# A Mamba and mixture-of-experts layer on eight cores: first-chunk decays in one run, 128-column spreads, no bias products

**Profile.** One profiled execution on the slowest core, in us unless ns is written; L12 is line 12 of the kernel. 1 busy time (PEld: TensorE's weight loads), 2 busy tenths in 40 slices (PEclk: granted clock), 3 DMA queues, 4 the chain that ended last, 5 costly groups with the idle time before them and its releaser, 6 DMA issues.

```text
span 136.3 us, 2647 instructions; the slowest of 8 cores (133.8 to 136.3 us)
## 1 busy us (share of the span) xinstructions
PE 118.3 (87%) x810; PEld 101.2 (74%) x810; DVE 93.0 (68%) x240; ACT 100.7 (74%) x335; POOL 85.0 (62%) x135
## 2 busy tenths in 40 slices
PE   0327999999948989999989989998999989999980
PEld 0216856756437469998969889998989969999980
DVE  3473585499676858996979999978999544342253
ACT  3565898899997349998667899778999615638931
POOL 6108999988596766999635899890899700530000
PEclk9999999999995599999999999999999999999999
DMA  2580277107995880000620000000000000000000
GB/s 64 92 187 2 50 275 270 66 10 138 299 296 206 278 325 2 0 5 0 191 117 7 2 0 0 19 5 0 0 0 5 22 0 0 5 5 0 0 19 19
DMA packets 6470, 10.16 MB, mean 75 GB/s; under 512 B 1536, under 2 KB 3256, under 8 KB 6456
## 3 DMA queue, kind: packets, MB, share of 16 engines
q1 hardware_dynamic: 5768, 9.85, 23.8%
q10 hardware_dynamic: 688, 0.15, 0.5%
HBM read 9.70 MB, written 0.29 MB: 73 GB/s over the span
## 4 chain that ended last, share of the span: by engine, by line
PE 59%; ACT 15%; DVE 10%; issue 5%; POOL 5%; DMA 2%; SPq 1%; DVEq 0%; POOLq 0%; ACTq 0%
PE hpsum L988 13%; PE opsum L1004 12%; ACT aring L674 5%; PE hpsum L828 5%; PE ypsum L910 5%; PE vb L886 4%; PE hpsum L802 3%; PE ypsum L1004 3%; PE vb L988 3%; ACT hb L726 2%; POOL pring L572 2%; DMA rows<-in_L_attn_conv_b 2%; DVE vb L1149 2%; DVE hst L1162 2%; PE work L935 1%
## 5 line engine op out<-in xcount | busy, mean ns | idle before, releaser
L572 POOL TENSOR_TENSOR pring<-hst,cb 128x512 f32<-128x512 f32 x32 | 40.7, 1274 | 4.9 <-DVE hst L1162 3.6
L674 ACT ACTIVATE aring<-delta,Amat 128x127 f32<-128x127 f32 x128 | 41.1, 397 | 0.1
L1162 DVE TENSOR_TENSOR_SCAN hst<-aring,vb 128x512 f32<-128x512 f32 x32 | 38.8, 1213 | 1.2 <-ACT aring L674 1.2
L726 ACT ACTIVATE hb<-hpsum,b_cols 128x128 f32<-128x128 f32 x108 | 30.5, 373 | 3.0 <-PE hpsum L988 2.3
L1004 PE MATMUL opsum<-w,hb 128*128 128x128 f32 x224 | 30.1, 277 | 0.4 <-DVE acc L1221 0.3
L988 PE MATMUL hpsum<-xft,w 128*128 128x128 f32 x224 | 29.6, 278 | 0.0
L1004 PEld LDWEIGHTS opsum<-w,hb 128*128 128x128 f32 x224 | 27.2, 191 | 1.1 <-issue 0.7
L988 PEld LDWEIGHTS hpsum<-xft,w 128*128 128x128 f32 x224 | 27.0, 192 | 0.5 <-issue 0.2
L1149 DVE TENSOR_TENSOR vb<-du,vb 128x512 f32<-128x512 f32 x32 | 21.9, 687 | 4.8 <-PE vb L886 3.7
L910 PE MATMUL ypsum<-ident,pring 128*128 128x128 f32 x92 | 15.3, 277 | 1.9 <-POOL pring L572 1.6
L886 PE MATMUL vb<-xd,pick 88*128 88x256 f32 x64 | 16.6, 349 | 0.3 <-DVE hst L1162 0.3
(11 more groups left out here) (150 smaller groups left out, 161.0 us busy)
## 6 DMA issues: line engine op xcount, KB each, us to landing
cb<-c_dram SPq DMA_DIRECT2D x8, 512.0 KB, 6.3
w<-in_L_ffn_W SPq DMA_DIRECT2D x2, 1024.0 KB, 9.2
conv_raw<-in_L_attn_conv_w SPq DMA_DIRECT2D x1, 512.0 KB, 5.4
out_x<-xo SPq DMA_DIRECT2D x4, 64.0 KB, 1.6
xs<-in_L_attn_x SPq DMA_DIRECT2D x1, 192.0 KB, 2.9
win<-in_L_attn_W_in ACTq DMA_DIRECT2D x1, 128.0 KB, 2.3
wz<-in_L_attn_W_in SPq DMA_DIRECT2D x1, 128.0 KB, 5.6
wout<-in_L_attn_W_out SPq DMA_DIRECT2D x1, 128.0 KB
```

The costliest lines, as they stand in the source:

```text
L572: pool.tensor_tensor(pring[:, i % RP, :, :, :], hst[:, 2 * p:2 * p + 2, :, :], cb[:, c % CBUF, 2 * p:2 * p + 2, :].unsqueeze(2).broadcast_ ...
L674: act.activation(aring[:, i % RA, s, h, 1:P], delta[:, h, c * P + 1:(c + 1) * P], ACT.Exp, scale=Amat[:, h, n:n + 1]).then_inc(exp_done, 1)
L726: last = act.activation(hb[:, i % HID, f, :], hidden_bank(c, e)[:, f * P:(f + 1) * P], ACT.Relu, bias=b1_cols[:, u:u + 1])
L1162: dve.tensor_tensor_scan(hst[:, 2 * p:2 * p + 2, :, :].rearrange("p s h t -> p (s h t)"), aring[:, i % RA, :, :, :].rearrange("p s h t -> ...
```

**Old kernel.**

| what | us |
|---|---|
| median of 3 runs | 137.98 (137.84 to 138.5) |
| the profiled execution, its own time | 138.06 |
| its span on the slowest core (core 1) | 136.3 |
| spans of all cores | 133.8 to 136.3 |
| PE busy, core 1 | 118.3 (87%) |
| ScalarE (ACT) busy | 100.7 (74%) |
| VectorE (DVE) busy | 93.0 (68%) |
| GpSimd (POOL) busy | 85.0 (62%) |

**Reference program.**

```python
def mamba(xn):                                  # one batch of 512 tokens
    xi, z = split(xn @ W_in)                    # 2 x 256
    xc = silu(depthwise_conv4(xi) + conv_b)
    dt_lo, B, C = split(xc @ W_xp, [8, 24])     # 8, 16, 16 columns
    delta = softplus(dt_lo @ W_dt + dt_bias)
    A = -exp(A_log)
    for t in tokens:
        h = h * exp(delta[t][:, None] * A) + (delta[t] * xc[t])[:, None] * B[t]
        y[t] = h @ C[t]
    y = (y + xc * D_skip) * silu(z)
    return y @ W_out
x = x + layernorm(mamba(layernorm(layernorm(x)) * g + b) + layernorm(x))
f = layernorm(x)
w = softmax over the two largest of f @ W_router + b_router
x = x + layernorm(sum_e w[e] * (relu(f @ W1[e] + b1[e]) @ W2[e] + b2[e]))
```

**Modification.**

1. `LEAD[0]` goes from 4 to 7 and the silus from step 2 to step 4: all 32 decays of chunk 0 come ahead of the silus. The silus' end and the softplus (step 10) then have no decay between them.
2. ScalarE, not VectorE, copies the projection's rows of chunks 1 to 3 (`xdc`), between the silus and the softplus table.
3. A spread has 128 columns, not 256 (the same row for both halves); `drive` reads it twice by a broadcast.
4. The bias products of `b1` on TensorE, their tiles, their two loads and the GpSimd work that made their operands (`chunk_selection`, `split_b1`) go; every relu adds the bias on ScalarE. One product of this kind was in use (chunk 2, expert 6).
5. The convolution of the later chunks is issued in four parts of two taps (steps 0, 9, 10, 12) rather than two of four (steps 3, 5).
6. The loads of `conv_b` and `A_log` change queues. All tables of steps have new values.

```diff
-PREPARE = {'pe_conv0': 3, 'pe_conv1': 5, 'pe_gate0': 0, 'act_silu': 2, 'pe_gate1': 6,
- 'pe_xdbl': 8, 'dve_xdbl': 17, 'pe_dt': 17, 'act_soft': 14}
-LEAD = {0: 4, 1: 3, 2: 2, 3: 1}
-DECAY = {1: 23, 2: 58, 3: 90}
+PREPARE = {'pe_conv0': 0, 'pe_conv1': 9, 'pe_conv2': 10, 'pe_conv3': 12, 'pe_gate0': 4,
+ 'act_silu': 4, 'pe_gate1': 16, 'pe_xdbl': 16, 'dve_xdbl': 25, 'pe_dt': 21, 'act_soft': 10}
+LEAD = {0: 7, 1: 3, 2: 2, 3: 1}
+DECAY = {1: 10, 2: 58, 3: 93}
...
@@ sync
-            sp.dma_start(rows[CBC:CBC + NH, :], conv_b.rearrange("(h p) -> h p", p=P)).then_inc(rows_loaded, 16)
+            sp.dma_start(Amat[:, :, :], A_log.rearrange("(h p) n -> p h n", p=P)).then_inc(alog_loaded, 16)
...
-            sp.wait_ge(b1_zeroed, 1)
-            sp.dma_start(b1_raw[0:FC, :, :], b1.rearrange("e (f p) -> f e p", p=P)).then_inc(b1_loaded, 16)
-            sp.dma_start(b1_raw[B1_LOW:BR, :, :], b1.rearrange("e (f p) -> f e p", p=P)).then_inc(b1_loaded, 16)
@@ gpsimd
-            pool.memset(b1_raw[:, :, :], 0.0).then_inc(b1_zeroed, 1)
...
             skip_weights()
-            chunk_selection()
-            split_b1()
@@ scalar
+            act.dma_start(rows[CBC:CBC + NH, :], conv_b.rearrange("(h p) -> h p", p=P)).then_inc(rows_loaded, 16)
...
+                act.wait_ge(xd_filled, 2)
+                act.activation(xdc[:, group(1)], work[0:C_ROW + NST, 0:REST], ACT.Copy).then_inc(xdc_ready, 1)
                 act.preload_act_table_set(SOFTPLUS_TABLES)
@@ tensor, spread_b
-                    last = pe.matmul(vb[i % VB][:, s, :, :], pick[:, n:n + 1].broadcast_to([XR, P]),
-                                     xd[:, span(c)].unsqueeze(1).broadcast_to([XR, NH, P]), start=True, stop=True)
+                    last = pe.matmul(vb[i % VB][:, s, NH - 1, :], pick[:, n:n + 1].broadcast_to([XR, P]), xd[:, span(c)],
+                                     start=True, stop=True)
@@ vector, drive
-                dve.tensor_tensor(v, du[:, :, span(c)].unsqueeze(1).broadcast_to([P, 2, NH, P]), v, ALU.mult).then_inc(drive_done, 1)
+                dve.tensor_tensor(v, du[:, :, span(c)].unsqueeze(1).broadcast_to([P, 2, NH, P]),
+                                  v[:, :, NH - 1, :].unsqueeze(2).broadcast_to([P, 2, NH, P]), ALU.mult).then_inc(drive_done, 1)
```

More of the change, by code:

```diff
@@ L16 @@
 EXP_LN_TABLES, SILU_TABLES, SOFTPLUS_TABLES = "natural_log_exp_and_others", "silu_and_others", "softplus"
-WARM = [0, 0, 0, 0, 0, 0, 0, 0]
-KEEP = {4: 1,
- 6: 3,
+KEEP = {5: 1,
+ 6: 1,
+ 7: 1,
  10: 2,
[L23 to L29, removed]
+ 16: 3,
+ 17: 2,
+ 18: 3,
+ 19: 1,
  20: 1,
- 25: 1,
- 26: 2,
- 37: 2,
+ 28: 1,
+ 29: 2,
+ 37: 3,
  39: 1,
- 41: 2,
- 42: 3,
- 44: 3,
+ 40: 6,
+ 41: 4,
+ 42: 1,
+ 43: 6,
+ 44: 2,
  45: 3,
[L39 to L42, removed]
+ 46: 6,
+ 47: 4,
+ 50: 3,
+ 51: 1,
  52: 4,
- 54: 5,
- 55: 1,
+ 53: 1,
+ 54: 1,
  57: 2,
- 58: 6,
- 59: 1}
+ 59: 6}
 DT_ROW, C_ROW, LOW_ROW = 0, 32, 64
-B1_LOW = 32
 STEPS = 32
[L57 to L65, removed]
-LEAD = {0: 4, 1: 3, 2: 2, 3: 1}
-DECAY = {1: 23, 2: 58, 3: 90}
-TURN_B1 = {'pe': 31, 'act': 36}
-STEP_INPUT = {1: 27, 2: 43, 3: 32}
-POOL_ADDS = {0: [1, 1, 1, 0, 1, 0, 0, 0],
[3 rows of a table removed]
-ACT_BIAS = {0: [1, 1, 1, 1, 1, 1, 1, 1],
[3 rows of a table removed]
[L79 to L82, removed]
-     'pe_out': 5,
[L84 to L88, removed]
+PREPARE = {'pe_conv0': 0,
+ 'pe_conv1': 9,
+ 'pe_conv2': 10,
+ 'pe_conv3': 12,
+ 'pe_gate0': 4,
+ 'act_silu': 4,
+ 'pe_gate1': 16,
+ 'pe_xdbl': 16,
+ 'dve_xdbl': 25,
+ 'pe_dt': 21,
+ 'act_soft': 10}
+LEAD = {0: 7, 1: 3, 2: 2, 3: 1}
+DECAY = {1: 10, 2: 58, 3: 93}
+TURN_B1 = {'pe': 28, 'act': 32}
+STEP_INPUT = {1: 24, 2: 35, 3: 36}
+POOL_ADDS = {0: [1, 1, 0, 0, 0, 0, 0, 0],
[3 rows of a table added]
+BEHIND = {0: {'pe_sum': 3,
+     'gate': 4,
+     'pe_turn_y': 5,
+     'act_turn_y': 2,
+     'pe_out': 5,
+     'resid': 6,
+     'act_rs1': 5,
+     'x1': 11,
+     'act_rs2': 6,
+     'xf': 11,
      'pe_turn_f': 8,
@@ L91 @@
      'pe_router': 8,
-     'top_two': 10,
+     'top_two': 11,
      'pool_top': 14,
-     'act_route': 13,
+     'act_route': 12,
      'pool_mask': 14,
-     'softmax': 15,
+     'softmax': 14,
      'pool_weights': 15,
-     'pool_shift': 12,
+     'pool_shift': 13,
      'pe_wr': 16,
-     'act_wr': 18,
-     'pe_b2': 18,
-     'act_b2': 21},
+     'act_wr': 15,
+     'pe_b2': 19,
+     'act_b2': 24},
  1: {'pe_sum': 1,
-     'gate': 2,
+     'gate': 5,
      'pe_turn_y': 2,
-     'act_turn_y': 5,
+     'act_turn_y': 6,
      'pe_out': 3,
@@ L110 @@
      'x1': 6,
-     'act_rs2': 10,
+     'act_rs2': 9,
      'xf': 9,
      'pe_turn_f': 8,
-     'act_turn_f': 10,
-     'pe_router': 8,
+     'act_turn_f': 9,
+     'pe_router': 11,
      'top_two': 10,
-     'pool_top': 10,
-     'act_route': 12,
+     'pool_top': 11,
+     'act_route': 13,
      'pool_mask': 11,
[L120 to L126, removed]
- 2: {'pe_sum': 1,
[L128 to L135, removed]
+     'softmax': 14,
+     'pool_weights': 15,
+     'pool_shift': 33,
+     'pe_wr': 17,
+     'act_wr': 17,
+     'pe_b2': 18,
+     'act_b2': 21},
+ 2: {'pe_sum': 1,
+     'gate': 4,
+     'pe_turn_y': 4,
+     'act_turn_y': 5,
+     'pe_out': 6,
+     'resid': 6,
+     'act_rs1': 7,
+     'x1': 6,
+     'act_rs2': 8,
      'xf': 9,
      'pe_turn_f': 9,
-     'act_turn_f': 7,
-     'pe_router': 9,
-     'top_two': 11,
+     'act_turn_f': 8,
+     'pe_router': 10,
+     'top_two': 10,
      'pool_top': 8,
@@ L143 @@
      'pool_mask': 8,
-     'softmax': 14,
-     'pool_weights': 12,
-     'pool_shift': 18,
+     'softmax': 15,
+     'pool_weights': 14,
+     'pool_shift': 24,
      'pe_wr': 16,
@@ L149 @@
      'pe_b2': 18,
[L150 to L155, removed]
-     'resid': 4,
[L157 to L177, removed]
[3 rows of a table removed]
-HIDDEN = {0: [12, 19, 20, 23, 27, 35, 36, 43],
[3 rows of a table removed]
-LAYER2 = {0: [16, 25, 30, 32, 35, 39, 40, 45],
[3 rows of a table removed]
-EXPERT = {0: [22, 29, 30, 36, 38, 41, 44, 48],
[3 rows of a table removed]
-OUTPUT = {0: 62, 1: 58, 2: 82, 3: 66}
+     'act_b2': 20},
+ 3: {'pe_sum': 0,
+     'gate': 4,
+     'pe_turn_y': 0,
+     'act_turn_y': 0,
+     'pe_out': 1,
+     'resid': 4,
+     'act_rs1': 3,
+     'x1': 10,
+     'act_rs2': 8,
+     'xf': 12,
+     'pe_turn_f': 9,
+     'act_turn_f': 14,
+     'pe_router': 16,
+     'top_two': 17,
+     'pool_top': 15,
+     'act_route': 24,
+     'pool_mask': 23,
+     'softmax': 30,
+     'pool_weights': 23,
+     'pool_shift': 18,
+     'pe_wr': 37,
+     'act_wr': 34,
+     'pe_b2': 43,
+     'act_b2': 44}}
+LAYER1 = {0: [8, 13, 13, 16, 21, 29, 34, 38],
[3 rows of a table added]
+HIDDEN = {0: [12, 14, 14, 26, 32, 35, 39, 42],
[3 rows of a table added]
+LAYER2 = {0: [15, 23, 28, 30, 35, 37, 43, 46],
[3 rows of a table added]
+EXPERT = {0: [25, 29, 32, 37, 38, 40, 44, 49],
[3 rows of a table added]
+OUTPUT = {0: 58, 1: 62, 2: 86, 3: 71}
 TAIL_STEPS = 72
-BIAS_FIRST = 5
 def mamba_moe_kernel(nc, x, ln_g, ln_b, W_in, conv_w, conv_b, W_xp, W_dt, dt_bias, A_log, D_skip,
@@ L212, in mamba_moe_kernel @@
     XR = LOW_ROW + RANK + NST
-    BR = B1_LOW + FC
     PAD = TAPS - 1
@@ L253, in mamba_moe_kernel @@
         brb = sb("brb", [P, E])
[L254 to L257, removed]
         ident = sb("ident", [P, P])
@@ L324, in mamba_moe_kernel @@
         w1_loaded, w2_loaded = [sem("w1_loaded0"), sem("w1_loaded1")], [sem("w2_loaded0"), sem("w2_loaded1")]
-        b1_loaded, ffn_loaded = sem("b1_loaded"), sem("ffn_loaded")
+        ffn_loaded = sem("ffn_loaded")
         zeroed, ident_zeroed, consts, ring_zeroed = sem("zeroed"), sem("ident_zeroed"), sem("consts"), sem("ring_zeroed")
-        b1_zeroed, chunk_zeroed, chunk_set, chunk_made = (sem("b1_zeroed"), sem("chunk_zeroed"), sem("chunk_set"),
-                                                          sem("chunk_made"))
-        b1_high, b1_made = sem("b1_high"), sem("b1_made")
         cols_turned, cols_copied = sem("cols_turned"), sem("cols_copied")
@@ L334, in mamba_moe_kernel @@
                                                         sem("w_folded"), sem("wxp_made"))
-        diag_made, pad_zeroed, idle_zeroed, idle_filled, ones_made = (
-            sem("diag_made"), sem("pad_zeroed"), sem("idle_zeroed"), sem("idle_filled"), sem("ones_made"))
+        diag_made, pad_zeroed, idle_zeroed, ones_made = (sem("diag_made"), sem("pad_zeroed"), sem("idle_zeroed"), sem("ones_made"))
         norm, rs_ready, xn_ready, xh_ready = sem("norm"), sem("rs_ready"), sem("xn_ready"), sem("xh_ready")
@@ L500, in skip_weights @@
                 last.then_inc(diag_made, 1)
[L502 to L520, removed]
             def step_input(c):
@@ L610, in _ @@
             act.dma_start(win[:, :], W_in[:, 0:DI]).then_inc(win_loaded, 16)
+            act.dma_start(rows[CBC:CBC + NH, :], conv_b.rearrange("(h p) -> h p", p=P)).then_inc(rows_loaded, 16)
             act.preload_act_table_set(EXP_LN_TABLES)
```

(73 more changed lines are left out.)

**Estimate beforehand.** ScalarE's program order was taken to bound the kernel up to 37 us, TensorE from about 50 us, with VectorE close behind. Sum: 137.98 - 1.7 (table loads) - 0.2 (conv_b) - 2.0 (spreads) = about 134.1 us, range 131.4 to 136.9.

**Outcome.** Run time went down by 2.4%.

| | kernel before | changed kernel |
|---|---|---|
| median, us | 138.05 (137.84 to 138.5) | 135.19 (134.32 to 136.82) |
| ratio to before | 1 | 0.976, 95% interval 0.973 to 0.980 |
| profiled execution, its time, us | 138.06 | 134.7 |
| its slowest core and span, us | core 1, 136.3 | core 6, 132.7 |
| PE, ACT, DVE, POOL busy, us | 118.3, 100.7, 93.0, 85.0 | 115.3, 98.5, 91.3, 76.0 |

The change is worth 2.4%, which is 3.3 us; the medians lie only 2.9 us apart because the ratio leaves out one of the four executions of the changed kernel, which was in a slower state (136.82 us). First the page of the changed kernel: the clock that TensorE was granted in 40 slices of the span, and the chain that ended last.

A forecast was written before the change was run, and what follows sets the result against it.

The forecast's parts named there:

- Two of ScalarE's table loads go, net 1.7 us in the first stage: First stage: two loads of 1.28 us each removed, less the projection's copy and a wait on ScalarE; net 1.7 us.
- GpSimd's cleared work adds nothing to the sum: First stage: chunk 0's scans can run earlier, but the carry still waits for ScalarE, so no gain was counted.
- Half the columns take half the time, 2 us in the middle stage: After 50 us: 0.2 us off each of twenty pairs' spreads, some 4 us, half counted as VectorE is nearly full.
- The bias product gives TensorE 0.4 us but costs ScalarE as much: Removing the bias product was to free 0.4 us of TensorE and cost ScalarE about as much.
- The earlier load of conv_b gives 0.2 us: Loading conv_b earlier may give 0.2 us, counted in the sum.
- The clock might fall in a further stretch, for 2.5 us: Less busy TensorE gets another lower-clock stretch, about 2.5 us; with other losses about 140.0 us; slower by over 0.5%: chance 0.07.

**Why the forecast time came, and by which way.**

The prediction said 134.1 us; 135.19 was measured, inside its range, and the direction was right. That the time came so near is luck: of the 3.9 us it counted, 0.5 came on the slowest core, and what it left out or put at nothing gave the rest.

The marks used here are the gates, VectorE's products of a chunk's y with silu(z), one behind each chunk's scan, and the first input of the experts, which follows the first gate.

The main cause of the measured gain of 3.3 us is not in the operations that were removed. It is a TensorE clock that no longer falls, and a better order of the work behind the scan. Between the slowest cores of the two profiled executions, 3.6 us apart, the clock makes 1.8 us, the order 1.3 and the first stage 0.5.

The clock: before, seven of eight cores were granted 0.50 (1.2 GHz rather than 2.4), six for 6.8 us and one for 3.4 us, at about 40 us. On the slowest core TensorE had been busy for 1.40 of the 3 us from 37 to 40 us. The lower clock cost it 1.8 us, by comparison with the one core that kept the full clock. In the kernel before, moving nothing but three idle products to stand just ahead of that stretch kept the clock on six cores and gave 1.3 us, ratio 0.991 (0.988 to 0.994).

The steps: from the first input of the experts to the last gate the slowest core takes 1.3 us less than the slowest core before, once the 0.85 us that the lower clock cost that core there are taken off. With the later chunks' steps put back in the changed kernel it took 137.28 us and not 135.19, and on six of its cores that stretch needed 1.7 us more. This is more than 1.3, as the old steps also run 0.7 us slower there than in the kernel that they came from.

Point by point:

- "Two of ScalarE's table loads go, net 1.7 us in the first stage." The loads went, and where nothing else is late they are worth about that. In the kernel before with this part alone (and idle products moved), from the first scan to the first decays of chunk 1 took 16.9 us on all cores rather than 18.1 to 19.1, a gain of 1.2 to 2.2 us; but its time was 137.44 us, as the clock fell on four cores. In the changed kernel three cores took 16.9 us too and had their first gate at 37.5 to 38.0 us. The other five took 18.5 to 19.1 us, no less than before, and the slowest had its gate at 40.11 against 40.57: 0.5 us. The step that failed is the wait: the prediction counted one for the projection and the step sizes (0.69 and 0.34 us on the slowest core) and none for the convolution, for which ScalarE waits 1.61 us there. TensorE stands still at 17 us for the first scan, and five cores go on at half rate up to 21.9 to 23.5 us (four products in 2.0 us, not 1.1). With one idle product in that gap, seven cores ran the four products in 1.1 us and reached the gate at 37.7 to 38.8 us.
- "GpSimd's cleared work adds nothing to the sum." So it was: on the slowest core GpSimd now waits 5.3 us for the first C rows, and its first product starts 0.9 us sooner.
- "Half the columns take half the time, 2 us in the middle stage." Wrong; it was nothing. The kernel with the wide spreads and all else changed took 134.67 us, ratio 0.975 against 0.976. The price was read from the durations of two overlapping records, 0.48 us; what a pair keeps TensorE from is the time from its first weight load to the next product's, 0.23 us before and after, and the loads have 128 columns in both forms. The Trainium skill, page TensorE: Matmul & The Clock Gate, section LDWEIGHTS, has a load cost by its columns alone, which makes an estimate of 107 ns for 128. The 0.115 us from one load to the next is near it; the load's own record, 0.19 us, is not.
- "The bias product gives TensorE 0.4 us but costs ScalarE as much." It ran for 0.50 us behind the last gate, in the tail, and the tail takes 26.9 us with it and without it. No run took it out alone.
- "The earlier load of conv_b gives 0.2 us." Not shown. The first scan started at 16.74 us in the mean of the eight cores, at 16.92 before; but in one execution the cores differ by 1 us, and the kernel before with three idle products moved had a mean of 17.32.
- "The clock might fall in a further stretch, for 2.5 us" stood as the way to end slower, and core 5 before, which never fell, was quoted only for that. It was the same row that held the gain. Of the 2.5 us between its span and the slowest, 1.8 are the clock and 0.7 an earlier first gate. By its own terms that worst case also adds up to 140.3 us, not 140.0. A stretch with a lowered clock on the path is a cost that a change can take away as well as add.
- The new values in the tables of steps were not priced at all. They were 1.3 us of the slowest core's 3.6.

What stays open: why the changed kernel keeps its clock. Its three idle products in their old place did not bring the fall back (ratio 0.981, interval 0.976 to 0.985), so other parts of its order suffice. Open too is why one core falls and another does not: before, two cores with TensorE busy for the same 1.55 of 3 us differed in this. The earlier place of the four parts of the convolution was not tried against the whole ones in the changed kernel. The price of a new wait was not measured either: ScalarE's later copy makes the rows of C for chunk 1 late, and GpSimd waits for them 0.7 to 1.7 us on five cores of the changed kernel and on none before.

**What to carry to other kernels.**

Read the time of a narrow product from the start of its load to the start of the next load, not from the durations of overlapping records. When cores differ, line them up at a few milestones: a stage that one core does a microsecond faster than the others, with the clock's value beside it, is a term of the sum in its own right. Where the metric is the slowest of eight cores, a change that helps seven and drops one to half the clock is a loss, as the idle product in the gap showed (seven cores at 130.0 to 131.5 us, one at 134.4).

**What the runs showed of the hardware.**

- TensorE starts each of these kernels at half rate, and the views do not say so: they print 1.00 until the trace's first record of the clock, which begins at 16.5 to 20.3 us in the kernel before and at 16.7 to 23.5 us in the changed one. Records of 384 columns are 0.64 us apart ahead of it and 0.32 us behind it. The same four products took 1.08 us on three cores and 2.0 on five in one execution. The Trainium skill warns in TensorE: Matmul & The Clock Gate, section Seeing it yourself, that records of the clock on trn2 are not always to be trusted. Here the records that exist agree with the durations; what misled was a stretch without one.
- The clock fell on one core and not on another that had done the same. In the kernel before, TensorE was busy for 1.55 us from 37 to 40 us on cores 0 and 5; core 0 was granted 0.50 from 40.0 us, core 5 kept 1.00.
- Keeping TensorE busier early did not keep the clock later. With one more idle product at 17 us, core 0 was granted 0.51 in the mean from 34 to 41 us of the profiled execution, and each timed execution had a core at 0.969 over its whole span; no core of the changed kernel was below 0.996.
- A load of ScalarE's table took 1.28 us every time. The Trainium skill, ScalarE: Activation LUTs, section What ACT_TABLE_LOAD costs, gives 1283 ns for the load; the traces agree. It adds a drain and comes to about 2.66 us for a switch; here the next operation starts 1.29 us after the load's start (load at 21.62 us, silu at 22.91 us on core 1 of the kernel before), so the measured price is 1.28.
